# A fused expert, scan, expert block on one Trainium2 core: the dt·u replicate ahead of the dt replicate in every slot, and a prologue written out by itself

**Profiler page.** How to read it: one execution, slowest core, us unless ns; L and a number is a source line. 1 busy time by engine, 2 the same in 40 slices (tenths; PEclk the granted TensorE clock), 3 DMA queues, 4 the chain that set the end, 5 groups by cost and what they waited for, 6 DMA issues and landing times. The chain is left out here.

```text
span 960.5 us, 8466 instructions
## 1 busy us (share of the span) xinstructions
PE 753.4 (78%) x2296; PEld 324.7 (34%) x2296; DVE 690.3 (72%) x1263; ACT 499.2 (52%) x924; POOL 440.1 (46%) x388
## 2 busy tenths in 40 slices
PE   0566497779879888897899887988789888778638
PEld 0232143224423343344333443344334333333212
DVE  0340387679967996789777986799678978899522
ACT  1146253746575556646664657555654656444312
POOL 0000444484546545644447444654465456656200
PEclk9988597779889988998799988998899899968958
DMA  4201400131033202330034103320233011302011
GB/s 138 99 1 55 131 0 1 56 102 30 1 122 110 55 1 100 87 101 0 1 131 129 26 1 122 110 55 1 89 106 81 1 56 49 82 1 88 12 55 44
DMA packets 32959, 58.38 MB, mean 61 GB/s; under 512 B 6064, under 2 KB 15504, under 8 KB 32912
## 3 DMA queue, kind: packets, MB, share of 16 engines
q1 hardware_dynamic: 31760, 56.15, 19.5%
q10 hardware_dynamic: 1152, 1.70, 0.5%
HBM read 38.70 MB, written 2.36 MB: 43 GB/s over the span
## 5 line engine op out<-in xcount | busy, mean ns | idle before, releaser
L1029 POOL TENSOR_TENSOR pS<-hS,Crep 128x512 f32<-128x512 f32 x256 | 325.6, 1276 | 338.0 <-DVE hS L798 337.8
L798 DVE TENSOR_TENSOR_SCAN hS<-aS,pU 128x512 f32<-128x512 f32 x256 | 309.6, 1210 | 0.0
L422 PE MATMUL pA<-stk,rep_sel 128*128 128x512 f32 x256 | 169.7, 663 | 97.5 <-ACT aS L594 97.0
L790 DVE TENSOR_TENSOR pU<-pU,Brep 128x512 f32<-128x512 f32 x256 | 176.3, 689 | 62.0 <-PE pU L431 61.9
L594 ACT ACTIVATE aS<-pA,a_neg 128x512 f32<-128x512 f32 x256 | 173.4, 677 | 34.7 <-PE pA L422 33.6
L637 ACT ACTIVATE hid<-tS 128x512 f32<-128x512 f32 x144 | 90.7, 630 | 159.2 <-DVE tS L901 158.6
L401 PE MATMUL pAcc<-hid,w2T 128*128 128x512 f32 x288 | 150.9, 606 | 1.1 <-ACT hid L637 1.0
L431 PE MATMUL pU<-stk,rep_sel 128*128 128x512 f32 x256 | 117.7, 460 | 18.0 <-DMA stk<-lo 11.7
L422 PEld LDWEIGHTS pA<-stk,rep_sel 128*128 128x128 f32 x256 | 53.4, 209 | 208.9 <-ACT aS L594 174.5
L901 DVE SCALAR_TENSOR_TENSOR tS<-bank_w,wbc 128x512 f32<-128x512 f32 x64 | 43.5, 680 | 72.4 <-PE bank_w L395 52.7
L395 PE MATMUL bank_x<-xnT_x,w1T 128*128 128x512 f32 x144 | 80.7, 643 | 5.8 <-DVE tS L901 4.4
(11 more groups left out here) (144 smaller groups left out, 817.0 us busy)
## 6 DMA issues: line engine op xcount, KB each, us to landing
wbc<-w_dram SPq DMA_DIRECT2D x64, 512.0 KB, 4.8
stk<-lo SPq DMA_DIRECT2D x64, 128.0 KB, 2.3
stk<-hi_dt SPq DMA_DIRECT2D x32, 128.0 KB, 2.3
stk<-hi_du SPq DMA_DIRECT2D x32, 128.0 KB, 2.3
x_in<-in_x SPq DMA_DIRECT2D x8, 256.0 KB, 7.0
out<-x SPq DMA_DIRECT2D x8, 256.0 KB, 2.6
hS<-in_rep_sel ACTq DMA_DIRECT2D x2, 256.0 KB, 6.9
w1T<-in_w1T ACTq DMA_DIRECT2D x2, 256.0 KB, 8.9
```

The lines of the kernel that those rows point to most:

```text
L422: pe.matmul(pA[:], rep_sel[:, s, :], stk[0][h][:, q, :], start=True, stop=True).then_inc(dtrep_ok, 1)
L790: dve.tensor_tensor(pU[g % 3][:], pU[g % 3][:], Brep[p][:], ALU.mult).then_inc(b_ok, 1)
L798: dve.tensor_tensor_scan(hS[k % 4][:], aS[k % 4][:], pU[g % 3][:], 0.0, ALU.mult, ALU.add).then_inc(h_ok, 1)
L1029: pool.tensor_tensor(pS[k % 8][:], hS[k % 4][:], Crep[p][:], ALU.mult).then_inc(p_ok, 1)
```

**Starting point.**

| | before |
|---|---|
| time, median of 3 | 966.87 us (963.7 to 969.98) |
| profiled execution | 962.25 us, span 960.5 us |
| TensorE matmul busy | 753.4 us (78%) |
| VectorE busy | 690.3 us (72%) |
| ScalarE busy | 499.2 us (52%) |
| GpSimd busy | 440.1 us (46%) |

**Computes.**

```python
x = L0_attn_x                                    # (8, 512, 128) float32
x = x + 0.5 * ffn(layernorm(x))                  # experts, "x" side
x = x + mamba(layernorm(x))                      # selective scan
x = x + 0.5 * ffn(layernorm(x))                  # experts, "w" side

def ffn(x):      # top-2 of 8 experts by sigmoid gate, computed densely, and one shared expert
    hidden = square(relu(einsum('nd,ehd->neh', x, w1)))
    moe = einsum('ned,ne->nd', einsum('neh,edh->ned', hidden, w2), we)   # we: zero outside the top 2
    return moe + square(relu(x @ cfc.T)) @ cproj.T

def mamba(x):    # D_MODEL 128, D_INNER 256, 16 states, 4 taps, rank 16
    xb, z = split(rmsnorm(x, norm_w) @ in_proj_w.T)
    u = silu(causal_conv4(xb) + conv_b)
    dt_low, B, C = split(u @ x_proj_w.T)
    dt = softplus(dt_low @ dt_proj_w.T + dt_proj_b)
    h[t] = exp(dt[t] * A) * h[t-1] + dt[t] * u[t] * B[t]      # over 512 steps, 256 x 16 states
    y = (h[t] * C[t]).sum(states) + u * D
    return rmsnorm((y * silu(z)) @ out_proj_w.T + x, norm_f_w)
```

**Modification.** In a slot, the replicate of dt for slot k + 2 is issued right behind that of dt·u, ahead of the slot's side work; before it came at the end of the slot before, ahead of that of dt·u. The convolution of the second half gets a bank of its own (`pAcc`), and the z projections follow in slot 16 in the banks of the convolutions. The rounding of the second half of dt·u (`hi_du`) moves from slot 27 to slot 28 on ScalarE, the last add to `x2` on VectorE from slot 1 to the start of slot 2, and four small operations of the layer norm before the scan from VectorE to GpSimd.

The prologue is a list of its own: it waits for fewer loads before the first gate, loads the second sequence and the expert weights earlier, spreads the first experts' first layers over six PSUM banks with the shared expert first, runs the convolutions and the z projections one after the other in four banks, and takes SiLU, softplus and the splitting by halves, with additions and multiplications of these on VectorE in place of GpSimd.

```diff
+        conv_bank = (bank["x"], pAcc)
+        up_bank = (bank["x"], pU[0], pU[1], pU[2], pA, pY)
+        UP_EARLY = 3
+        first_order = (E,) + tuple(range(E))
+        first_conv, first_z = (bank["x"], pU[0]), (pU[2], pY)
+        first_dt, first_B, first_C = (pU[0], pU[1]), pAcc, bank["x"]
...
-        Y_TAP = ((14, 14, 14, 14), (15, 15, 15, 16))
-        Y_Z, Y_SILU, Y_XP = (14, 15), 17, 19
+        Y_TAP = ((14, 14, 14, 14), (15, 15, 15, 15))
+        Y_Z, Y_SILU, Y_XP = (16, 16), 17, 19
         Y_DT, Y_EX, Y_LG, Y_TM, Y_HI = (20, 21), 21, 22, 24, 25
-        Y_DT2, Y_DTU, Y_SPLIT = (24, 24), (25, 26), (26, 27)
+        Y_DT2, Y_DTU, Y_SPLIT = (24, 24), (25, 26), (26, 28)
...
-        W_ST, W_NORM, W_XN, W_T, W_SWT, W_FIN = 8, 9, 10, 11, 18, 1
+        W_ST, W_NORM, W_XN, W_T, W_SWT, W_FIN, W_ADD = 8, 9, 10, 11, 18, 1, 2
...
...
-            sp.dma_start(bias_bc[:], t["lb_bias"].unsqueeze(0).unsqueeze(0).broadcast_to([P, GR, E])).then_inc(loads_first, 16)
-            sp.dma_start(rev[:].rearrange("p a e -> p (a e)"), t["rev"]).then_inc(loads_first, 16)
+            sp.dma_start(ident[:], t["ident"]).then_inc(loads_gate, 16)
+            sp.dma_start(gateT[:], t["gateT"]).then_inc(loads_gate, 16)
+            sp.dma_start(bias_bc[:], t["lb_bias"].unsqueeze(0).unsqueeze(0).broadcast_to([P, GR, E])).then_inc(loads_top, 16)
+            sp.dma_start(rev[:].rearrange("p a e -> p (a e)"), t["rev"]).then_inc(loads_top, 16)
+            load_x(1, 1)
...
-                                last = pe.matmul(bank["x"][:, s:L], tapT[:, TAPS - 1 - s, h * P:(h + 1) * P], xmT[:, 0:L - s],
+                                last = pe.matmul(conv_bank[h][:, s:L], tapT[:, TAPS - 1 - s, h * P:(h + 1) * P], xmT[:, 0:L - s],
                                                  start=(s == 0), stop=(s == TAPS - 1))
                                 if s == TAPS - 1:
-                                    last.then_inc(full["x"], 1)
+                                    last.then_inc(conv_full[h], 1)
                     for h in range(HV):
                         if k == Y_Z[h]:
-                            if h == 0:
-                                pe.wait_ge(xmT_ok, m + 1)
-                            else:
-                                pe.wait_ge(zc_ok, m * HV + h)
-                            pe.matmul(pAcc[:], inzT[:, h * P:(h + 1) * P], xmT[:], start=True, stop=True).then_inc(zfull_ok, 1)
+                            pe.wait_ge(xz_ok, m * HV + h + 1)
+                            pe.matmul(conv_bank[h][:], inzT[:, h * P:(h + 1) * P], xmT[:], start=True, stop=True).then_inc(zfull_ok, 1)
                     if k == Y_XP:
-                        pe.wait_ge(xz_ok, m * HV + HV)
                         project((silu_ok, m + 1), [xpT[:, h, :] for h in range(HV)], [u_[1 - p][h] for h in range(HV)])
                     for h in range(HV):
                         if k == Y_DT[h]:
...
                     if k + 2 < NT:
                         replicate_dtu(n, k + 2)
+                        replicate_dt(n, k + 2)
                     elif more(n):
                         replicate_dtu(n + 1, k + 2 - NT)
+                        replicate_dt(n + 1, k + 2 - NT)
                     if k == SUM_LAG - CG and n > 0:
                         state_sum(n - 1, NT // CG - 1)
                     if k >= SUM_LAG and (k - SUM_LAG) % CG == 0:
                         state_sum(n, (k - SUM_LAG) // CG)
                     side_slot(k, n, p, parts)
-                    if k + A_PE < NT:
-                        replicate_dt(n, k + A_PE)
-                    elif more(n):
-                        replicate_dt(n + 1, k + A_PE - NT)
-            def constants():
+            def first_up(j):
+                if j == 0:
+                    pe.wait_ge(loads_act, 16 * N_ACT)
+                if j == len(up_bank):
+                    pe.wait_ge(relu_ok["x"], 1)
+                elif j > len(up_bank):
+                    pe.wait_ge(t_ok["x"], j - len(up_bank))
+                pe.matmul(up_bank[j % len(up_bank)][:], w1T[:, first_order[j], :], xnT["x"][0][:], start=True, stop=True).then_inc(full["x"], 1)
+            def first_down(j):
+                pe.wait_ge(hid_ok["x"], j + 1)
+                last = pe.matmul(pAcc[:], w2T[:, first_order[j], :], hid[j % 2][:], start=(j == 0), stop=(j == E))
+                last.then_inc(hid_used["x"], 1)
+            def first_project(out_bank, read, lhs, rhs):
+                pe.wait_ge(*read)
+                for i, (a, b) in enumerate(zip(lhs, rhs)):
+                    last = pe.matmul(out_bank[0:a.shape[-1], :], a, b, start=(i == 0), stop=(i == len(lhs) - 1))
+                last.then_inc(full["x"], 1)
+            def gate_slots(n, p, slots):
+                for k in slots:
+                    side_slot(k, n, p, ("g",))
+            def prologue():
+                pe.wait_ge(loads_gate, 16 * N_TWO)
+                gate_slots(-2, 0, range(W_SWT))
+                for j in range(UP_EARLY):
+                    first_up(j)
+                gate_slots(-2, 0, range(W_SWT, NT))
+                for j in range(UP_EARLY, len(up_bank)):
+                    first_up(j)
+                first_down(0)
+                first_up(len(up_bank))
+                gate_slots(-1, 1, range(W_SWT))
+                for j in range(1, E + 1):
+                    first_down(j)
+                    if j + len(up_bank) <= E:
+                        first_up(j + len(up_bank))
+                pe.wait_ge(oT_ok["x"], 1)
+                untranspose("x", (t_ok["x"], E), oT)
+                pe.wait_ge(xm_ok, 1)
+                pe.wait_ge(x1_ok, 1)
+                transposes("x", xm).then_inc(full["x"], 1)
                 pe.wait_ge(loads_sp, 16 * N_SP)
-                pe.wait_ge(loads_act, 16 * N_ACT)
                 pe.wait_ge(setup, N_SETUP)
-            pe.wait_ge(loads_first, 16 * N_FIRST)
-            schedule(iteration, side, constants)
+                pe.wait_ge(xmT_ok, 1)
+                for h in range(HV):
+                    for s in range(TAPS):
+                        last = pe.matmul(first_conv[h][:, s:L], tapT[:, TAPS - 1 - s, h * P:(h + 1) * P], xmT[:, 0:L - s],
+                                         start=(s == 0), stop=(s == TAPS - 1))
+                    last.then_inc(conv_full[h], 1)
+                for h in range(HV):
+                    pe.matmul(first_z[h][:], inzT[:, h * P:(h + 1) * P], xmT[:], start=True, stop=True).then_inc(zfull_ok, 1)
+                gate_slots(-1, 1, range(W_SWT, NT))
+                first_project(bank["x"], (half["silu"], 1), [xpT[:, h, :] for h in range(HV)], [u_[0][h] for h in range(HV)])
+                for h in range(HV):
+                    first_project(first_dt[h], (dbl_ok, 1), [dtT[:, h * P:(h + 1) * P]], [dbl[0:RK, :]])
+                first_project(first_B, (dbl_ok, 1), [state_sel[ROW_B:ROW_B + NS, :]], [dbl[ROW_B:ROW_B + NS, :]])
+                first_project(first_C, (dbl_ok, 1), [state_sel[ROW_C:ROW_C + NS, :]], [dbl[ROW_C:ROW_C + NS, :]])
+                pe.wait_ge(rl_ok, HV)
+                pe.wait_ge(zc_ok, HV)
+            schedule(iteration, side, prologue)
         @block.scalar
...
+            def first_hidden(j):
+                if j == 0:
+                    act.wait_ge(full["x"], 1)
+                    act.activation(tS[0][:], up_bank[0][:], ACT.Relu).then_inc(relu_ok["x"], 1)
+                    act.wait_ge(relu_ok["x"], 1)
+                else:
+                    act.wait_ge(t_ok["x"], j)
+                if j >= 2:
+                    act.wait_ge(hid_used["x"], j - 1)
+                act.activation(hid[j % 2][:], tS[j % 2][:], ACT.Square).then_inc(hid_ok["x"], 1)
+            def first_abs(h):
+                act.wait_ge(full["x"], UX_FIN + 4 + h)
+                act.activation(ab[:, h, :], first_dt[h][:], ACT.Abs, bias=dtb[:, h:h + 1]).then_inc(ab_ok, 1)
+                act.activation(rl[:, h, :], first_dt[h][:], ACT.Relu, bias=dtb[:, h:h + 1]).then_inc(rl_ok, 1)
+            def first_log(h):
+                ex, ln1, q1, q2 = (half["ex1"], half["lg"], half["sq1"], half["sq2"]) if h == 0 else (ex1_ok, lg_ok, sq1_ok, sq2_ok)
+                act.wait_ge(ab_ok, h + 1)
+                act.activation(ab[:, h, :], ab[:, h, :], ACT.Exp, scale=-1.0).then_inc(ex, 1)
+                act.wait_ge(ex, 1)
+                act.activation(lg[:, h, :], ab[:, h, :], ACT.Ln, bias=1.0).then_inc(ln1, 1)
+                act.wait_ge(ln1, 1)
+                act.activation(dt_[:, h, :], lg[:, h, :], ACT.Square).then_inc(q1, 1)
+                act.wait_ge(q1, 1)
+                act.activation(dt_[:, h, :], dt_[:, h, :], ACT.Square, bias=sp_b[:, 0:1], scale=SP_S).then_inc(q2, 1)
+            def first_hi(h):
+                act.wait_ge(dt_ok, h + 1)
+                act.activation(hi_dt[:, h, :], dt_[:, h, :], ACT.Copy).then_inc(half["hi_dt"] if h == 0 else hid_dt_ok, 1)
+                act.wait_ge(dtu_ok, h + 1)
```

(148 more changed lines are left out.)

44 lines of the change are left out of this document (14 added, 30 removed).

**After the run.** Run time went down by 5.0%.

The changed kernel takes 918.59 us (median of 4 runs, 917.99 to 919.79) beside 967.12 us of the kernel before: a ratio of 0.950, with a 95% interval from 0.947 to 0.953. The profiled execution took 919.79 us, with a span of 918.0 us.

The account below looks back on a forecast made before the run. The prediction took a serial prologue and a steady state with VectorE nearly full as the limits: 966.9 - 25 (prologue) - 11 (iterations: 14 from the rounding less 3 for the replicate swap) = 931 us, range 914 to 946 us.

Parts of the forecast that it names:

- The prologue is one serial chain, and what it loses comes off the end: Prologue: nothing of it overlaps a scan, so time saved there comes off the end one for one; 25 us in all.
- 7 us from the earlier start: Prologue start: VectorE, held until 16.71 us by the load of rev, waits for the input alone; top-2 still needs rev; 7 us.
- 8 us in the first experts, by six banks, at 1.4 us for each of nine: Prologue, first experts: 20.9 us for nine, each waiting for one bank, become 12.6 us with six banks; 8 us back.
- 4 us from the convolutions to the projection of dt: Prologue, first tap to dt projection, 17.4 us: convolutions without a reader between them and SiLU by halves save 4 us.
- 8 us in softplus, splitting and transfers: Prologue, dt projection to first replicate, 24.5 us: work by halves, partly on VectorE, starts the first half's transfers 8 us earlier.
- In the iterations VectorE waits once: Steady state: VectorE is nearly full but idles once per iteration, 4.69 us, for an expert's first layer.
- 14 us from the rounding's slot: Iterations: rounding one slot later mostly removes the stall from ScalarE's 2.42 us wait for GpSimd; 2 us in each of 7.
- 3 us lost by the swap of the replicates: Iterations: the swap puts one matmul between a scan and the next expert, costing 3 us.
- the term for the prologue: Whole prologue: stage savings sum to 27 us, counted as 25 because stages may hand waits to each other.

**Why the time was forecast within its range, and which terms were off.**

The main cause of the outcome is in two parts. The shorter prologue makes about half of it (20.6 of 42.5 us between the two traces): with the new prologue and every slot of the iterations as before, the kernel took 942.03 us, 0.971 of the kernel before beside 0.950 for the whole change, and its scans took as long as before (785.4 and 784.6 us from the first to the last). The rest is in the iterations, 20.6 us of the stretch of scans, and no single edit owns it. With the other edits in place, it takes the rounding of dt·u in slot 28 (put back in slot 27, the stretch is 778.4 us in place of 764.0) together with either the norm operations on GpSimd or the new order of the replicates (with both put back it is 780.1 us; with either one alone put back, 761.3 and 760.5).

A part of what the edits save is given back where TensorE's clock falls. A kernel that differs from the changed one only in eight repeated matmuls per iteration, which keep TensorE busy in slot 19, has 90 us at half clock in the stretch in place of 152, a stretch of 739.9 us in place of 764.0, and a time of 894.5 us. The same shows in slots 20 to 22 (means of the iterations 1 to 6): with norm operations and replicates both put back they take 10.2 us, 3.6 of them at half clock; with the norm operations alone put back 10.9 and 3.3; with the replicates alone put back 10.0 and 2.8; in the changed kernel 13.1 and 8.4; and with TensorE kept busy 9.6 and none.

- **"The prologue is one serial chain, and what it loses comes off the end."** Right: the stretch of scans did not grow by more than 0.8 us when the prologue alone was exchanged.
- **"7 us from the earlier start."** Off: 1.7 us. VectorE does start at 4.00 us in place of 16.71, but ScalarE was held by its own issuing of transfers until 11.69 us, and in VectorE's list the input of the second sequence, which arrived only at 21.46 us, stands ahead of the first top-2. The step that failed is that the load of rev was taken for the only limit of the top-2.
- **"8 us in the first experts, by six banks, at 1.4 us for each of nine."** Right in the sum: 20.92 us became 12.37 us. The pace was slower, about 1.5 us each for eight: the shared expert and six of the first layers already ran ahead of this stage.
- **"4 us from the convolutions to the projection of dt."** Off in size: 2.4 us. The second convolution is no longer stopped by a reader, but the first ran longer: the stretch of its eight matmuls took 5.85 us at a mean granted clock of 0.62, where it had taken 5.09 us at 0.72.
- **"8 us in softplus, splitting and transfers."** Right: 24.45 us became 16.09 us. In all, the prologue gave 20.5 us in this pair of traces, where 25 were counted.
- **"In the iterations VectorE waits once."** Wrong: beside the 4.69 us in slot 29 it waited four times for 1.8 to 2.4 us in slots 19 to 24 of the same iteration. This hid the gains that other edits could bring.
- **"14 us from the rounding's slot."** Right for the changed kernel, where putting it back cost 14.4 us of the stretch. As the mechanism was told, it would have been worth this much by itself, and that is false: on top of the new prologue alone it took 0.9 us off the stretch. Slot 29 did lose 2.25 us, but slots 0, 7 and 8 got 1.8 us longer. In slot 7 of one iteration the mean clock was 0.58, behind a slot in which TensorE was as idle as in the kernel without this edit, where the clock stayed at 1.00; over the iterations, slots 7 and 8 have 2.8 us at half clock in place of none.
- **"3 us lost by the swap of the replicates."** In the changed kernel the stretch is 3.5 us shorter with the old order, which is near the noise (0.942 to 0.949 of the kernel before, beside 0.947 to 0.953), and the reason given is not the cause. The slots 3 to 6 and 24 to 28, each with an expert's matmuls, are as long in both orders to 0.02 us. The swap takes 1.9 us out of slot 19 and, where the norm operations are on GpSimd, gives 3.1 us back in slots 20 to 22. With the norm operations on VectorE it is a gain of 18.8 us.
- **Left out: the four small norm operations.** Two of them took 1276 ns each on VectorE beside a GpSimd multiplication, for four elements per partition. Moving them took 2.3 us out of slots 11 to 13 in each iteration. What came of it depends on the replicates: with their old order it is a gain of 19.6 us, with the new one the stretch is 2.7 us shorter without it.

So the iterations gave 20.6 us where 11 were counted, and the prologue 20.5 where 25 were. That the time came out within the range owes something to luck: two gains nobody had counted met a loss by the clock that nobody had counted either, and the term for the prologue was too high.

The Trainium skill says of TensorE's clock ("TensorE: Matmul & The Clock Gate", section "What's actually happening"): "the default state is throttled, and activity releases the throttle". By this rule, the trace agrees in two places: the first matmuls of the experts took 0.91 us each and those 6 us later 0.51, and behind slot 19, in which TensorE was busy for 0.07 of 2.78 us, the granted clock was at half, where with 1.91 us of work in it it stayed at 1.00.

Two things stay open. That the clock hands gains back is shown for slots 20 to 22 by an experiment, and for slots 7 and 8 by rows alone. Why 3 us at half clock follow the same idle stretch in one iteration and 17 us in the next, and why this is worse with both edits than with either one, was not tried.

**What to carry to other kernels.**

Before an edit that saves a microsecond in a slot is priced, look at the granted clock in the slots behind TensorE's idle stretches: here that is where edits worth 2 us per iteration were won or lost, and repeated matmuls into a bank that TensorE already held brought more on top of the edits (24.1 us) than all edits of the slots together (20.6 us). What they would bring in the kernel before was not tried. Test an edit both ways, taken out of the final kernel and added to the old one: the same edit was worth 14.4 us in one and 0.9 us in the other. And look at the median length of tiny VectorE operations: one that is as long as a GpSimd operation beside it, and ends with it, is likely waiting for it.

**What the runs showed of the hardware.**

- A VectorE multiplication of 128 x 4 elements took 1276 ns at the median while GpSimd worked on a 128 x 512 multiplication, and 136 ns ahead of it; on GpSimd itself the same takes 202 ns.
- In slot 19 TensorE was busy for 0.07 of 2.78 us; behind it the clock was at half for 17 us in iterations 2 and 5 and for 3 to 7 us in the iterations 1, 3, 4 and 6. With 1.91 us of work in that slot it stayed at full speed in iteration 2.
- 64 additional matmuls made the stretch of scans 24.1 us shorter and took its time at half clock from 152 to 90 us.
- At the start of a profile the granted clock can read 1.00 where the clock is not full: at 24.91 us four matmuls of an expert's size took 0.91 us each under it, and at 30.77 us two took 0.51 us each.
